# GpSimd waits for the low part of the third attention's inputs before its own work

## The chip, the cores and the metric

The kernel runs on the 8 cores of one Trainium2 chip. Each core computes two of the sixteen batches and exchanges nothing with the others. The time is that of the slowest core in microseconds on the device. A core has TensorE (matrix products; PE in the rows), VectorE (DVE), ScalarE (ACT), GpSimd (POOL) and SyncE (SP), which issues all DMAs here. Each engine works through its own list of instructions in order and waits on semaphores.

## The reference

Two transformer blocks follow each other on tokens x of 16 x 112 x 256, with a context of 16 x 375 x 192:

```
# block 1 (16 heads of 64)
x = attn(ln(x), ln(x), Wq1, Wk1, Wv1, Wo1, bo1) + x      # first attention, "a"
x = attn(ln(x), context, Wq2, Wk2, Wv2, Wo2, bo2) + x    # second attention, "b"
h = ln(x) @ Wp + bp;  a, gate = split(h)                 # feed-forward, "c"
x = a * gelu(gate) @ Wf + bf + x
# block 2 (16 heads of 16)
out = attn(x, context, Wq, Wk, Wv, Wo, bo)               # third attention, "d"
h   = ln(out)
ffn = gelu(h @ W1 + b1) @ W2 + b2                        # feed-forward, "e"
x   = x + out + ffn
```

All of it is in float32, and the third attention's input is x itself, without a layer norm.

## The kernel before

The stages a, b, c, d and e follow each other, with edges that overlap: keys and values of d, for example, are computed while b and c end. Both batches of a core (2 x 112 tokens) go through the projections together and through the attention one after the other. The order of the work on each engine is written out by hand, in `tensor_program`, `scalar_program`, `vector_program`, `pool_program` and `sync_program`; nothing is reordered.

**Products in two parts.** An operand in float32 is split into a high part, rounded to a shorter format by a copy, and a low part, the remainder (value minus high part). A product is three matmuls: high x high, high x low, low x high. `split3` (lines 213 to 223) issues for each tile of 128 the products with the inputs' high part first (lines 217, 218), then waits for the low part if one is told, and issues the products with that (line 222).

**Inputs of a projection.** `norm_turn` (line 273) turns the tokens with TensorE into PSUM. `norm_scalar` (ACT) copies them as the high part `xT_hi`, `norm_full` (DVE, line 333 for the third attention) as the full value `xT`, and `norm_lo` (DVE, line 345) subtracts: `xT_lo = xT - xT_hi`, both inputs in SBUF. It adds to the semaphore `ln_lo`, 2 in each of the rounds 0 to 3 (first attention, second attention, feed-forward, third attention).

**Weights.** The high parts are made by ACT or GpSimd, the low parts ("remainders", line 401, `w_lo` and the like) mostly by GpSimd: in `pool_program`, `lo(...)` subtracts and `hi_lo(...)` also makes the high part (line 466). W1 and W2 of the last feed-forward are done behind the third attention's inputs.

**The tokens' biases.** GpSimd adds the rows of the biases to the residual tokens while no other engine reads them. For the last one (line 495) it waits until TensorE has turned the tokens (`ln_turned`), for the first batch at 3 x 2 + 1, for the second at 3 x 2 + 2.

**The third attention.** TensorE turns the tokens, runs five matmuls on the identity (`keep_clock`), projects the queries of head group 0 (the first products that read `xT_lo`) and 1, and the last values (`d_tensor_values`, line 231), and then works through 16 steps: scores (line 1084), maximum on DVE (line 1190), exponentials on ACT (line 1202), turn (line 1099), heads (line 1117). A head group's queries leave PSUM through ACT (`d_q_hi`, line 1177) and DVE (`d_q_lo`, line 1183).

The last feed-forward begins with a layer norm whose variance power (line 271) is the next instruction on GpSimd behind W2.

Of the kernel before, what the change touches and what calls it, by code (L numbers as in the profile page):

```python
# [21 lines left out]
B = BATCHES // CORES  # L22
# [245 lines left out]
def norm_pool(nc, pool, k, r, b, n=1):  # L268

    pool.wait_ge(k.ln_step, 3 * (B * CHAIN[r] + b + n))  # L270
    nc.gpsimd.tensor_tensor(k.ln_rs[:, b:b + n], k.ln_ve[:, b:b + n], k.half[:, 0:n], ALU.pow).then_inc(k.ln_rstd, n)  # L271
# [83 lines left out]
def weight_tiles(k, w):  # L355

    if w[:2] in ("wq", "wk", "wv") and w[2] in "12":
        i = "qkv".index(w[1])
        hi, lo, raw = (k.wh1, k.wl1, k.raw1) if w[2] == "1" else (k.wh2, k.wl2, k.raw2)
        width = INNER if w[2] == "2" else 512 if w[1] == "v" else 256  # L360
        at = width * "abcd".index(w[3]) if w[3:] else 0
        c = slice(at, at + width)
        return ("wv1" if w[:3] == "wv1" else w), hi[i][:, :, c], lo[i][:, :, c], raw[i][:, :, c]
    if w[:2] == "wp":
        c = slice(512 * int(w[2]), 512 * (int(w[2]) + 1))
        return "wp", k.wph[:, :, c], k.wpl[:, :, c], k.wp_raw[:, :, c]
    name, half = (w[:-1], "ab".index(w[-1])) if w[-1] in "ab" else (w, 0)
    tiles = {"wo2": (k.woh2, k.wol2, k.wo2_raw), "wk3": (k.wkh3, k.wkl3, k.wk3_raw), "wv3": (k.wvh3, k.wvl3, k.wv3_raw),
             "wf": (k.wfh, k.wfl, k.wf_raw), "w1": (k.w1h, k.w1l, k.w1_raw), "w2": (k.w2h, k.w2l, k.w2_raw),
             "wq3": (k.wqh3, k.wql3, k.wq3_raw)}[name]  # L370
    if name == w:
        return name, *(t[:, :, :] for t in tiles)
    if name == "w1":
        return name, *(t[:, :, FF // 2 * half:FF // 2 * (half + 1)] for t in tiles)
    return name, *(t[:, 4 * half:4 * half + 4, :] for t in tiles)
# [13 lines left out]
def weight_lo(eng, k, w, done):  # L389
    eng.wait_ge(k.hi_pool if w in POOL_HI else k.w_hi, HI[w])  # L390
    if w[:3] == "ctx":
        b = int(w[3])
        eng.tensor_tensor(k.ctxT[:, b, 1, :], k.ctx_raw[:, b, 0, :], f32(k.ctxT[:, b, 0, :]), ALU.subtract
                          ).then_inc(k.ctx_lo, 1)
        eng.wait_ge(k.ctx_lo, b + 1)
        eng.tensor_tensor(k.ctxT[CR:128, b, 2, :], k.ctx_raw[CR:128, b, 1, :], f32(k.ctxT[CR:128, b, 2, :]), ALU.subtract
                          ).then_inc(done, 1)
        eng.wait_ge(done, LO[w])
        return
    _, hi, lo, raw = weight_tiles(k, w)  # L400
    eng.tensor_tensor(lo, raw, f32(hi), ALU.subtract).then_inc(done, 1)  # L401
# [47 lines left out]
def pool_program(nc, pool, k):  # L449
    nc.gpsimd.memset(k.half[:, :], -0.5).then_inc(k.half_set, 1)  # L450
    nc.gpsimd.memset(k.ident[:, :], 0.0).then_inc(k.ident_set, 1)
    pool.wait_ge(k.ident_set, 1)
    nc.gpsimd.affine_select(out=k.ident[:, :], in_=k.ident[:, :], compare_op=ALU.not_equal, fill=1.0, base=0,
                            pattern=[[-1, 128]], channel_multiplier=1).then_inc(k.ident_set, 1)

    pool.wait_ge(k.half_set, 1)
    norm_pool(nc, pool, k, 0, 0, B)

    def lo(*names):
        for w in names:  # L460
            weight_lo(nc.gpsimd, k, w, k.lo_pool)

    def hi_lo(w):
        load, hi, _, raw = weight_tiles(k, w)
        pool.wait_ge(k.loaded[load], 16)
        nc.gpsimd.tensor_copy(hi, raw).then_inc(k.hi_pool, 1)
        lo(w)

    def add_row(r, row):

        for b in range(B):
            pool.wait_ge(k.ln_normed, B * r + b + 1)
            nc.gpsimd.tensor_tensor(k.x[:, b, :], k.x[:, b, :], k.rows[:, row, :], ALU.add).then_inc(k.x_biased, 1)

    lo("wq1a", "wk1a", "wv1a", "wv1b", "ctx0", "wk2")
    pool.wait_ge(k.loaded["rows"], 16)
    add_row(0, 0)
    lo("wv2", "wq2")
    pool.wait_ge(k.a_av, 2 * B)
    nc.gpsimd.memset(k.b_P[:, :, S:SP], 0.0).then_inc(k.pad2_set, 1)  # L480
    norm_pool(nc, pool, k, 1, 0, B)
    add_row(1, 1)
    lo("ctx1", "wo2a", "wo2b")
    lo("wk3", "wv3", "wp0", "wp1", "wp2", "wp3", "wfa", "wfb")
    norm_pool(nc, pool, k, 2, 0)
    pool.wait_ge(k.b_norm, B_STEPS)
    hi_lo("wq3")
    pool.wait_ge(k.b_av, U * B)
    nc.gpsimd.memset(k.d_P[:, :, :, S:SP].rearrange("p q j n -> p (q j) n"), 0.0).then_inc(k.pad3_set, 1)
    norm_pool(nc, pool, k, 2, 1)  # L490
    add_row(2, 2)
    d_pool_value_biases(nc, pool, k)
    for b in range(B):
        pool.wait_ge(k.ln_turned, 3 * B + b + 1)
        nc.gpsimd.tensor_tensor(k.x[:, b, :], k.x[:, b, :], k.rows[:, 4, :], ALU.add).then_inc(k.x_biased, 1)
    lo("w1a", "w1b")
    hi_lo("w2a")
    hi_lo("w2b")
    for b in range(B):
        norm_pool(nc, pool, k, 4, b)  # L500
    for b in range(B):
        pool.wait_ge(k.x_biased, 3 * B + b + 1)
        pool.wait_ge(k.y_rows, b + 1)
        nc.gpsimd.tensor_tensor(k.x[:, b, :], k.x[:, b, :], k.y[:, b, :], ALU.add).then_inc(k.x_biased, 1)
# [661 lines left out]
def d_pool_value_biases(nc, pool, k):  # L1166

    pool.wait_ge(k.loaded["bv"], 16)
    pool.wait_ge(k.x_done, 2 * B)
    for b in range(B):  # L1170
        ins = nc.gpsimd.tensor_copy(k.d_v[:, b, :, :, 1, :], k.bv[:, :, :].unsqueeze(1).to_broadcast([ST, NS, H, DL]))
        ins.then_inc(k.bv_set, 1)
# [487 lines left out]
def program(nc, a, out):  # L1660
    with ExitStack() as ctx:
        k = Core()
        place(nc, k)
        k.psum = ctx.enter_context(nc.psum_tensor("banks", [128, 8, 512], F32))
        k.bank = [k.psum[:, i, :] for i in range(8)]
        semaphores(nc, ctx, k)

        block = ctx.enter_context(nc.Block(no_gpsimd_drain=True))

        @block.sync  # L1670
        def _(sp):
            sync_program(nc, sp, k, a, out)

        @block.gpsimd
        def _(pool):
            pool_program(nc, pool, k)

        @block.scalar
        def _(act):
            scalar_program(nc, act, k)  # L1680

        @block.vector
        def _(dve):
            vector_program(nc, dve, k)

        @block.tensor
        def _(pe):
            tensor_program(nc, pe, k)
# [64 lines left out]
```

## Time and profile before

| | us |
|---|---|
| median of 3 runs | 228.08 (226.62 to 228.09) |
| the profiled execution | 227.62 |
| its span on the slowest core | 225.8 |
| spans of the eight cores | 219.9 to 225.8 |
| busy on that core: PE, PEld | 204.5, 169.9 |
| busy: ACT, DVE, POOL | 144.9, 143.1, 76.0 |
| share of PE in the chain that ended last | 67% |

The span runs from a core's first to its last instruction; what lies around it (1.8 us here) is in the time too. A row of a timeline gives the start from the span's begin, the duration, the engine, the line of the kernel and the instruction with output and inputs; in square brackets stands how long the engine had been idle before it and what it waited for. The granted clock is that share of TensorE's full speed which the chip gave it: 1.00 is 2.4 GHz and 0.50 is 1.2 GHz.

### The profile page before, as it was taken

Reading aid. Unit: us, or ns where it says so; the run is one execution under the profiler, and the core shown is the slowest. Engines: PE = TensorE matmul, PEld = TensorE weight load, DVE = VectorE, ACT = ScalarE, POOL = GpSimd, SP = SyncE. Lnnn points to the kernel's source line nnn. Section 1 sums busy time; section 2 is a strip of 40 time slices with the busy share of each in tenths; the row PEclk is TensorE's granted clock in tenths of the full one; section 3 lists DMA queues with packets and bytes.
Section 4 is the critical chain, followed back from the end, with each engine's and each line's share of the span. In section 5 each row is a group of like instructions: output and inputs, shape, how many; then the busy total and the mean of one; then the engine's idle time right before and its main releaser. Section 6 shows DMA issues by size and latency. Waiting matters only on the chain.

```text
span 225.8 us, 4628 instructions; the slowest of 8 cores (219.9 to 225.8 us)
## 1 busy us (share of the span) xinstructions
PE 204.5 (91%) x1738; PEld 169.9 (75%) x1738; DVE 143.1 (63%) x297; ACT 144.9 (64%) x401; POOL 76.0 (34%) x56
## 2 busy tenths in 40 slices
PE   7767899689999999999999998899749999998894
PEld 6666977577887878687787887899647677777893
DVE  3645357861357998976968857624665887596532
ACT  2544959694366988976966766434315998586761
POOL 2401986507260356554700065000597000000400
PEclk9999589999999999999999999999976999999999
DMA  4899999940200005000004500000000000000001
GB/s 127 203 255 337 283 283 380 316 174 3 90 3 0 3 0 187 3 0 3 0 3 141 232 3 1 3 1 0 3 0 0 0 3 3 1 4 0 0 3 41
DMA packets 5282, 17.46 MB, mean 77 GB/s; under 512 B 606, under 2 KB 3228, under 8 KB 3980
## 3 DMA queue, kind: packets, MB, share of 16 engines
q1 hardware_dynamic: 5260, 17.17, 23.9%
q8 instruction: 14, 0.23, 0.4%
q14 instruction: 8, 0.07, 0.1%
HBM read 16.93 MB, written 0.23 MB: 76 GB/s over the span
## 4 chain that ended last, share of the span: by engine, by line
PE 67%; DVE 9%; ACT 7%; DMA 6%; issue 5%; SPq 3%; POOL 1%; DVEq 0%; ACTq 0%; POOLq 0%
PE banks L231 14%; PE banks L217 8%; PE banks L222 8%; PE banks L218 7%; DMA wv_raw<-in_wv 6%; PE banks L779 5%; PE banks L765 4%; PE banks L1084 4%; PE banks L751 4%; PE banks L1099 4%; PE banks L600 3%; DVE xT_lo L345 3%; SPq L408 3%; ACT a_probs L637 2%; PE banks L1117 2%
## 5 line engine op out<-in xcount | busy, mean ns | idle before, releaser
L271 POOL TENSOR_TENSOR ln_rstd<-ln_var_eps,minus_half 112x1 f32<-112x1 f32 (+1 forms) x6 | 3.8, 638 | 54.3 <-DVE ln_var_eps L257 54.3
L231 PE MATMUL banks<-ctxT,wk_hi 128*128 128x378 f32 x60 | 18.7, 366 | 1.4 <-ACT a_probs L637 1.1
L843 ACT ACTIVATE b_probs<-banks,b_neg_max 112x375 f32<-112x375 f32 x32 | 18.1, 572 | 2.8 <-DVE b_neg_max L831 2.6
L1202 ACT ACTIVATE d_probs<-banks,d_neg_max 112x375 f32<-112x375 f32 x32 | 18.1, 573 | 2.1 <-DVE d_neg_max L1190 1.8
L854 DVE TENSOR_SCALAR b_probs<-b_probs,b_rsums 112x375 f32<-112x375 f32 x32 | 17.2, 579 | 0.6
L217 PE MATMUL banks<-xT_hi,wq_hi 128*128 128x224 f32 x40 | 12.2, 327 | 5.2 <-ACT a_q L606 3.8
L1190 DVE TENSOR_REDUCE d_neg_max<-banks 112x2 f32<-112x750 f32 x16 | 14.9, 937 | 3.3 <-PE banks L1084 2.8
L231 PE MATMUL banks<-wv_hi,ctxT 128*126 128x512 f32 (+1 forms) x54 | 16.8, 371 | 0.0
L401 POOL TENSOR_TENSOR wv_lo<-wv_raw,wv_hi 128x1024 fp32r<-128x1024 f32 (+2 forms) x4 | 10.5, 2639 | 15.0 <-ACT wv_hi L386 15.0
L831 DVE TENSOR_REDUCE b_neg_max<-banks 112x2 f32<-112x750 f32 x16 | 14.9, 931 | 0.3 <-PE banks L751 0.2
L217 PEld LDWEIGHTS banks<-xT_hi,wq_hi 128*128 128x128 f32 x40 | 8.8, 220 | 7.2 <-issue 4.9
L803 ACT ACTIVATE b_k_hi<-banks 128x378 fp32r<-128x378 f32 x16 | 7.9, 491 | 9.2 <-PE banks L231 9.2
L231 PEld LDWEIGHTS banks<-ctxT,wk_hi 128*128 128x128 f32 x60 | 9.9, 188 | 5.0 <-issue 3.2
L231 PE MATMUL banks<-ctxT,wk_lo 128*128 128x378 f32 x40 | 13.4, 336 | 0.0
L222 PE MATMUL banks<-xT_lo,wq_hi 128*128 128x224 f32 x40 | 9.2, 316 | 4.6 <-DVE xT_lo L345 4.6
L637 ACT ACTIVATE a_probs<-banks,a_neg_max 112x112 f32<-112x112 f32 x32 | 11.0, 378 | 3.5 <-DVE a_neg_max L627 3.5
L808 DVE TENSOR_TENSOR b_k_lo<-banks,b_k_hi 128x378 fp32r<-128x378 f32 x16 | 8.8, 549 | 6.5 <-ACT b_k_hi L803 6.5
L231 PE MATMUL banks<-wv_lo,ctxT 128*126 128x512 f32 (+1 forms) x36 | 12.9, 364 | 0.0
L779 PE MATMUL banks<-b_probsT,b_v 126*64 126x112 f32 x192 | 12.7, 267 | 0.1
L765 PE MATMUL banks<-ident,b_probs 112*126 112x112 f32 x96 | 12.6, 267 | 0.0
L1099 PE MATMUL banks<-ident,d_probs 112*126 112x112 f32 x96 | 12.3, 264 | 0.2 <-DVE d_probsT L1221 0.2
L1099 PEld LDWEIGHTS banks<-ident,d_probs 112*126 112x126 f32 x96 | 9.4, 140 | 3.9 <-issue 3.7
(173 smaller groups left out, 645.7 us busy)
## 6 DMA issues: line engine op xcount, KB each, us to landing
wv_raw<-in_wv SPq DMA_DIRECT2D x2, 1024.0 KB, 15.3
wp_raw<-in_wp SPq DMA_DIRECT2D x1, 2048.0 KB, 18.9
w_raw<-in_w SPq DMA_DIRECT2D x2, 1024.0 KB, 6.4
wk_raw<-in_wk SPq DMA_DIRECT2D x5, 256.0 KB, 5.5
wq_raw<-in_wq SPq DMA_DIRECT2D x4, 256.0 KB, 5.6
wk_raw<-in_wk SPq DMA_DIRECT2D x1, 1024.0 KB, 15.0
wo<-in_wo SPq DMA_DIRECT2D x1, 1024.0 KB, 19.5
wq_raw<-in_wq SPq DMA_DIRECT2D x1, 1024.0 KB, 21.6
```

The lines of the kernel that those rows point to most:

```text
L217: nc.tensor.matmul(out, wh(t), xh(t), start=start and t == 0, stop=False)
L218: nc.tensor.matmul(out, wl(t), xh(t), start=False, stop=False)
L222: ins = nc.tensor.matmul(out, wh(t), xl(t), start=False, stop=stop and t == kt - 1)
L231: ins = nc.tensor.matmul(out, c if turned else w, w if turned else c, start=(i == 0), stop=(i == len(passes) - 1))
L637: ins = nc.scalar.activation(k.a_P[:, p, j, u, :], k.bank[2 * p + j][0:N, u * N:(u + 1) * N], ACT.Exp, bias=k.a_nm[:, p, j, u:u + 1], accu ...
L765: ins = nc.tensor.transpose(k.bank[4 + j][0:ST, s * N:(s + 1) * N], k.b_P[:, 2 * (w % B_BUFS) + j, ST * s:ST * (s + 1)], k.ident[0:N, 0:N])
L779: ins = nc.tensor.matmul(k.bank[6][64 * j:64 * j + 64, 0:N], k.b_v[:, s, h * DH:(h + 1) * DH], k.b_PT[:, w % 2, j, s * N:(s + 1) * N], sta ...
L831: nc.vector.tensor_reduce(k.b_nm[:, p, :], k.psum[0:N, 2 * p:2 * p + 2, 0:S], AX.X, ALU.max, negate=True).then_inc(k.b_max, 1)
L843: nc.scalar.activation(k.b_P[:, 2 * (w % B_BUFS) + j, 0:S], k.bank[2 * p + j][0:N, 0:S], ACT.Exp, bias=k.b_nm[:, p, j:j + 1], accum_out=k. ...
L854: ins = nc.vector.tensor_scalar(at, at, k.b_rc[:, p, j:j + 1], None, ALU.mult)
L1099: ins = nc.tensor.transpose(k.bank[4 + j][0:ST, s * N:(s + 1) * N], k.d_P[:, i % 2, 2 * half + j, ST * s:ST * (s + 1)], k.ident[0:N, 0:N])
L1202: nc.scalar.activation(k.d_P[:, i % 2, 2 * half + j, 0:S], k.bank[2 * half + j][0:N, 0:S], ACT.Exp, bias=k.d_nm[:, half, j:j + 1], accum_o ...
```

## The change

GpSimd gets one wait more, for `ln_lo` at 4 x 2 = 8, ahead of the two additions of the biases. With it everything that follows in its program waits too: W1's remainders, and W2's high parts and remainders.

```diff
--- before.py
+++ after.py
@@ -490,6 +490,7 @@
     norm_pool(nc, pool, k, 2, 1)
     add_row(2, 2)
     d_pool_value_biases(nc, pool, k)
+    pool.wait_ge(k.ln_lo, 4 * B)
     for b in range(B):
         pool.wait_ge(k.ln_turned, 3 * B + b + 1)
         nc.gpsimd.tensor_tensor(k.x[:, b, :], k.x[:, b, :], k.rows[:, 4, :], ALU.add).then_inc(k.x_biased, 1)
```

## Rows read from the trace of the kernel before

**Rows 1.** The cores: span and mean granted TensorE clock.

```profile
core 0: 225.8 us, clock 0.970
core 2: 225.5 us, clock 0.970
```

**Rows 2.** Chain that ended last, core 0: start, us, what.

```profile
161.75 5.16 DVE xT_lo L345
...
170.08 1.23 PE banks L1084 x12
...
171.34 0.95 DVE d_neg_max L1190
```

**Rows 3.** Timeline of DVE, core 0, 161 to 178 us.

```profile
161.75 5.14 DVE L345 TENSOR_TENSOR xT_lo<-xT,xT_hi 128x448 fp32r<-128x448 f32 x1
168.23 0.45 DVE L1183 SCALAR_TENSOR_TENSOR d_q_lo<-banks,bq_scaled,d_q_hi 128x224 fp32r<-128x224 f32 x1 [1.34 <-ACT d_q_hi L1177]
169.51 0.45 DVE L1183 SCALAR_TENSOR_TENSOR d_q_lo<-banks,bq_scaled,d_q_hi 128x224 fp32r<-128x224 f32 x1 [0.83 <-ACT d_q_hi L1177]
171.34 1.79 DVE L1190 TENSOR_REDUCE d_neg_max<-banks 112x2 f32<-112x750 f32 x2 [1.38 <-PE banks L1084]
...
177.76 0.94 DVE L1190 TENSOR_REDUCE d_neg_max<-banks 112x2 f32<-112x750 f32 x1 [0.22 <-PE banks L1084]
```

**Rows 4.** Timeline of POOL, core 0, 160 to 203 us.

```profile
160.40 1.41 POOL L495 TENSOR_TENSOR x_tokens<-x_tokens,bias_rows 112x256 f32<-112x256 f32 x2 [18.87 <-PE banks L285]
161.76 4.65 POOL L401 TENSOR_TENSOR w_lo<-w_raw,w_hi 128x1024 fp32r<-128x1024 f32 x2
166.35 1.44 POOL L466 CAST w_hi<-w_raw 128x1024 fp32r<-128x1024 f32 x1
167.87 2.36 POOL L401 TENSOR_TENSOR w_lo<-w_raw,w_hi 128x1024 fp32r<-128x1024 f32 x1
...
171.29 2.38 POOL L401 TENSOR_TENSOR w_lo<-w_raw,w_hi 128x1024 fp32r<-128x1024 f32 x1
202.38 0.55 POOL L271 TENSOR_TENSOR ln_rstd<-ln_var_eps,minus_half 112x1 f32<-112x1 f32 x1 [28.71 <-DVE ln_var_eps L257]
```

**Rows 5.** Timelines of PE and of ACT (167.75), core 0, 162 to 177 us.

```profile
162.10 0.27 PE L218 MATMUL banks<-xT_hi,wq_lo 128*128 128x224 f32 x1
166.94 0.77 PE L222 MATMUL banks<-xT_lo,wq_hi 128*128 128x224 f32 x2 [4.57 <-DVE xT_lo L345]
...
170.01 0.67 PE L1084 MATMUL banks<-d_k_hi,d_q_hi 32*112 32x378 f32 x4
...
176.96 0.42 PE L1084 MATMUL banks<-d_k_hi,d_q_hi 32*112 32x378 f32 x2
...
167.75 0.45 ACT L1177 ACTIVATE d_q_hi<-banks,bq_scaled 128x224 fp32r<-128x224 f32 x1 [6.13 <-PE banks L222]
```

**Rows 6.** Stretches: length; PE, PEld, DVE, ACT, POOL busy; PEclk; DMA share; GB/s.

```profile
14.00:16.00 2.00, 0.71 (x6) 0.56 (x6) 0.86 (x2) 1.52 (x4) 0.00 (x0) 1.00 0.87 283
22.00:24.00 2.00, 0.85 (x4) 0.88 (x5) 0.00 (x0) 2.00 (x5) 2.00 (x1) 0.70 1.08 374
167.00:168.00 1.00, 1.00 (x5) 1.00 (x6) 0.00 (x0) 0.25 (x1) 0.92 (x2) 0.50 0.00 0
173.00:174.00 1.00, 0.98 (x10) 0.82 (x11) 0.22 (x2) 1.00 (x4) 0.67 (x1) 1.00 0.00 0
```

**Rows 7.** Timelines of DVE, then of POOL (7.86, 38.25), core 0, before 45 us.

```profile
8.92 0.69 DVE L345 TENSOR_TENSOR xT_lo<-xT,xT_hi 128x448 fp32r<-128x448 f32 x1
...
40.77 2.50 DVE L647 TENSOR_TENSOR a_probs<-a_probs,a_rsums 112x448 f32<-112x448 f32 x1
...
44.39 0.62 DVE L647 TENSOR_TENSOR a_probs<-a_probs,a_rsums 112x448 f32<-112x448 f32 x1
...
7.86 1.27 POOL L401 TENSOR_TENSOR wk_lo<-wk_raw,wk_hi 128x512 fp32r<-128x512 f32 x1 [0.28 <-ACT wk_hi L386]
...
38.25 4.54 POOL L401 TENSOR_TENSOR wv_lo<-wv_raw,wv_hi 128x2048 fp32r<-128x2048 f32 x1 [2.24 <-ACT wv_hi L386]
```

## The prediction

> **What bounds the kernel now.** I read five views in this order.
>
> First the cores. The time is that of the slowest core, and [rows 1] shows two that are nearly level, core 0 (225.8 us, mean granted clock 0.970) and core 2 (225.5 us, 0.970). Whatever is gained must be gained on both. I work on core 0.
>
> Then the chain of waits [rows 2]. The third attention's input is turned by TensorE, scaled by DVE and ACT, and split into a high and a low part. The low part, `xT_lo` of line 345, is on the chain from 161.75 us for 5.16 us. Behind it stands TensorE until 170.08, the first scores, and the first maximum of DVE at 171.34. So every microsecond that `xT_lo` takes is a microsecond of the kernel.
>
> Then DVE by time [rows 3] against GpSimd by time [rows 4]. `xT_lo` starts at 161.75 and takes 5.14 us, to 166.89. The same instruction of the same shape took 0.69 us in the first round, and another two-input DVE instruction of 448 elements, `a_probs` at 44.39, took 0.62 us with GpSimd idle [rows 7]. What runs on GpSimd in the 5.14 us? The second of the two bias additions ends at 161.81 (160.40 + 1.41), and W1's two remainders run without a gap from 161.76 for 4.65 us, to 166.41. `xT_lo` ends 0.48 us after them. I looked for the same pattern elsewhere: `a_probs` at 40.77 took 2.50 us and ended at 43.27, which is 0.48 us after GpSimd's `wv_lo` (38.25 + 4.54 = 42.79), and the `xT_lo` of the first round ended at 9.61, 0.48 us after `wk_lo` (7.86 + 1.27 = 9.13) [rows 7]. My reading: a DVE instruction with two inputs in SBUF stands still while a GpSimd instruction that began earlier runs, and does its own work when that ends. The 5.14 us are 4.66 us of standing still and 0.48 us of work.
>
> Then TensorE by time [rows 5] and the granted clock in stretches [rows 6]. TensorE has issued the four products of the high part by 162.37 (162.10 + 0.27) and then has nothing for 4.57 us, since its next two matmuls read `xT_lo`. From 166.94 its pace is half of what it was: the granted clock of 167 to 168 is 0.50, that is 1.2 GHz, and only in 173 to 174 it is 1.00 again, 2.4 GHz. The fall comes behind the 4.57 us without a matmul. The standstill thus costs twice, once as idle time and once more as half pace behind it.
>
> **The change part by part.** One wait is added on GpSimd, in front of the two bias additions. Nothing is removed, no other engine's instructions change, and no DMA moves.
>
> *The first bias addition starts later.* It waited for the third turn of the tokens (160.40) and now waits for the count of `xT_lo`. A semaphore handover on this path takes about 0.05 us (166.89 to 166.94), so it starts about 0.05 us after `xT_lo` has ended.
>
> *`xT_lo` loses its standstill.* GpSimd had been idle for 18.87 us before 160.40 [rows 4], so with the wait nothing of it runs beside `xT_lo`. I take 0.62 us, of the row with GpSimd idle; the upper bound is 0.69 us, of the first round, which was held a little [rows 7]. It ends at 162.37 instead of 166.89. **Term one: 4.52 us** (4.45 by the other row). TensorE ends its four products at 162.37 and can go on at 162.42, after 0.05 us instead of 4.57.
>
> *The clock stays at 2.4 GHz.* From the end of `xT_lo` to the first maximum there are now 171.34 - 166.89 = 4.45 us. At full clock: TensorE issues from 166.94 to 170.01 in 3.07 us thirteen matmuls (two of the first head group's queries, six of the second's, five of the values) before the scores, all at 0.50, so half of that, 1.54 us. The other path to the scores is no longer: the pair of 0.77 us halved is 0.39, then ACT 0.45 and DVE 0.45 [rows 3, 5] and three handovers of 0.05, 1.44 us. From the start of six scores to their maximum a later step at full clock needs 0.80 us (176.96 to 177.76) [rows 3, 5]. Together 0.05 + 1.54 + 0.80 = 2.39 us. **Term two: 4.45 - 2.39 = 2.06 us.** Its bounds: nothing, if the clock falls anyway; 3.0 us, if the whole stretch at 0.50 from 166.94 to 173 were halved on the path. I take 2.06 because behind the first maximum the path runs over ACT (exponentials, query parts, exponentials), which the clock doesn't touch, and TensorE only has to be ahead of it: twelve more query matmuls at full pace are done in half the time and long before ACT needs them.
>
> *GpSimd's chain is pushed later.* The additions, W1's remainders, and W2's copies and remainders ran from 160.40 to 173.67 (171.29 + 2.38), 13.27 us, in which the first copy of W2 took 1.44 us, while `xT_lo` finished beside it. I don't count on that copy becoming shorter. From 162.42 the chain ends at 175.7. Queued behind it is only the variance power of the last layer norm, which comes at 202.38 after 28.71 us of idling [rows 4]; 6.6 us earlier is 195.8, still 20 us later than 175.7. The readers of W1 and W2 come behind that norm. The second user, the last addition of the tokens, is at the end. Cost: nothing, covered by those 20 us. If they were gone, the cost would be at most the push of 2.0 us.
>
> *What runs beside the pushed chain.* Now DVE's query remainders and the first maxima fall under it. Two of these remainders (168.23 and 169.51) ran while GpSimd computed `w_lo` (from 167.87) and took 0.45 us each, and two maxima took 1.79 us together from 171.34 under another `w_lo`, against 0.94 for one without [rows 3, 4]. They read PSUM and at most one SBUF tensor. Cost: nothing; the bounds are in the third rival.
>
> Here the Trainium skill is weighed. "SBUF — State Buffer", section "Who interferes with whom", says that VectorE and GpSimd share a port pair as an exclusive lock, that the first to start holds it for its whole instruction, and that a VectorE instruction with two SBUF inputs takes part. By that rule `xT_lo` would have been let in at the end of the first of W1's remainders, half way through the 4.65 us, and term one would be about 2.2 us and the sum about 4.3 us; the trace let it in only behind both, and the measured 5.14 us decides.
>
> *Sum.* 4.52 + 2.06 = 6.6 us. The profiled execution took 227.62 us (225.8 us of span and 1.8 us around it), so **221.0 us**. Its time is 0.46 us below the median of the three timed runs, 228.08; made from the median the result would be 221.5.
>
> **The rivals.**
>
> *The standstill goes, the clock falls all the same (0.14).* With queries and scores quicker, TensorE waits for ACT's exponentials soon after, and that could bring the clock down. For: the clock was 0.70 in 22 to 24, where TensorE was busy for 0.85 of 2 us. Against: in 14 to 16 it was busy for 0.71 of 2 us and the clock stayed 1.00 [rows 6], and the waits that I expect are below 1 us. Then only term one is left: 227.62 - 4.52 = 223.1 us.
>
> *The change doesn't touch the cause (0.05).* It would be so if `xT_lo` stood still for another reason, or if the count waited for were reached earlier. Each round adds two to it, eight are waited for, and the fourth round's come with `xT_lo` itself; and the end at 0.48 us behind a GpSimd instruction, three times, speaks for GpSimd. Time: 227.6 us.
>
> *GpSimd's pushed chain shuts DVE out at the query remainders (0.03).* It would begin at 162.42, and DVE's first query remainder at about 163.4 would be held as `xT_lo` was, and what follows it too, to the end of the chain at 175.7. The first maximum would then come no earlier than 175.7 instead of 171.34: 4.4 us lost, 232.0 us. It decides as soon as a remainder or a maximum under the chain takes over 3 us. Against it are the four instructions of 0.45 and about 0.9 us named above. If DVE got in at each boundary between instructions, it would be a wash.
>
> *The gain is partly given back by a later wait (0.04),* 224 to 226 us. From 176 us on TensorE is at its limit, so I see no place for it, and give it little.
>
> **How the numbers follow.** The forecast has 0.74. The range 219.6 to 223.8 takes in, below, the forecast with the larger bound for the clock (227.62 - 4.52 - 3.0 = 220.1) and half a microsecond for the lower run (226.62 against 227.62), and above the first rival with the 0.46 us between the profiled run and the median (223.6). Outside lie the three other rivals, 0.12, and a few in a hundred of the first two. About 1% (2.3 us) is what a measurement of this kernel can tell from no change. Faster by more: 0.74 + 0.14 and nearly all of the part given back, 0.91. Within 1%: 0.06. Slower by more: 0.03.
>
> **What would show it.** Right: `xT_lo` of the third attention at 0.6 to 0.7 us, the first bias addition of GpSimd behind its end, a granted clock of 1.00 in the ten microseconds behind, 2.3 to 2.5 us from its end to the first maximum instead of 4.45, `w_lo` still 2.3 us each, query remainders of 0.45 us, and the last variance power about 6.6 us earlier. Wrong: a long `xT_lo` although GpSimd is idle; a clock of 0.50 behind it; a DVE instruction of several microseconds beside `w_lo`; TensorE idling in the last layer norm for longer than now, which would be a gain given back.

## The result: slower, with the standstill gone

The change makes the kernel slower, by about 1%. Five executions took 228.6 to 235.1 us, median 231.17, against a median of 228.08 of the kernel before; the ratio is 1.012, with an interval of 1.006 to 1.018. I had forecast 221.0 us. (The ratios leave out the executions that count as disturbed, and the counts of cores in the experiments leave out only three, of values_late, before_fill3 and dense_in_step6, in which all four cores of one die show a clock of 0.81 to 0.88; the medians are of all executions.)

The profiled execution took 231.17 us. Cores of the changed kernel, span and mean granted clock:

```profile
core 0: 229.4 us, clock 0.918
...
core 2: 225.9 us, clock 0.932
core 3: 216.3 us, clock 0.992
core 4: 215.1 us, clock 0.997
...
core 6: 227.0 us, clock 0.932
```

In [rows 1] the slowest cores stood at a clock of 0.970. Now five cores are at 215 to 218 us, below the shortest span that the kernel before showed (219.9 in its profiled execution, 219.1 in the 41 that ran beside the experiments), and three at 226 to 229 with a clock of 0.92 to 0.93. The change did what was expected on five cores, and something else on three.

DVE and GpSimd on core 4, one of the five (timeline: start, duration, engine, line, instruction, in brackets the idle time before and its releaser):

```profile
157.38 0.63 DVE L345 TENSOR_TENSOR xT_lo<-xT,xT_hi 128x448 fp32r<-128x448 f32 x1
159.06 0.45 DVE L1184 SCALAR_TENSOR_TENSOR d_q_lo<-banks,bq_scaled,d_q_hi 128x224 fp32r<-128x224 f32 x1 [1.06 <-ACT d_q_hi L1178]
...
160.55 1.78 DVE L1191 TENSOR_REDUCE d_neg_max<-banks 112x2 f32<-112x750 f32 x2 [0.36 <-PE banks L1085]
...
158.09 1.43 POOL L496 TENSOR_TENSOR x_tokens<-x_tokens,bias_rows 112x256 f32<-112x256 f32 x2 [20.92 <-DVE xT_lo L345]
159.47 4.70 POOL L401 TENSOR_TENSOR w_lo<-w_raw,w_hi 128x1024 fp32r<-128x1024 f32 x2
...
168.66 2.36 POOL L401 TENSOR_TENSOR w_lo<-w_raw,w_hi 128x1024 fp32r<-128x1024 f32 x1
191.59 0.55 POOL L271 TENSOR_TENSOR ln_rstd<-ln_var_eps,minus_half 112x1 f32<-112x1 f32 x1 [20.57 <-DVE ln_var_eps L257]
```

`xT_lo` takes 0.63 us where [rows 3] had 5.14. GpSimd starts behind it, its chain ends at 171.02, and 20.57 us pass before its next instruction. From the end of `xT_lo` (158.01) to the first maximum are 2.54 us instead of 4.45. From the start of `xT_lo` to the end of the span core 4 needs 57.7 us, core 0 of the kernel before needed 64.05: 6.3 us gained.

Core 0 is the comparison that matters. Up to 165 us it does the same as core 4, 0.02 to 0.03 us earlier. Stretches of core 0 of the changed kernel (length; busy PE, PEld, DVE, ACT, POOL; granted clock; DMA share; GB/s):

```profile
161.00:162.00 1.00, 1.00 (x10) 0.85 (x8) 1.00 (x2) 0.50 (x2) 1.00 (x2) 1.00 0.00 0
162.00:163.00 1.00, 0.17 (x3) 0.17 (x4) 0.31 (x1) 1.00 (x6) 1.00 (x1) 1.00 0.00 0
...
165.00:166.00 1.00, 1.00 (x10) 0.65 (x6) 0.79 (x2) 1.00 (x5) 0.92 (x2) 0.86 0.00 0
166.00:167.00 1.00, 1.00 (x8) 0.74 (x6) 0.81 (x2) 0.99 (x4) 1.00 (x1) 0.50 0.00 0
...
180.00:190.00 10.00, 10.00 (x86) 7.25 (x84) 5.77 (x9) 4.67 (x15) 0.00 (x0) 0.50 0.01 2
```

and of core 4, where the same four microseconds leave the clock at 1.00:

```profile
162.00:163.00 1.00, 0.17 (x3) 0.14 (x4) 0.33 (x1) 1.00 (x6) 1.00 (x1) 1.00 0.00 0
...
166.00:167.00 1.00, 0.93 (x8) 0.60 (x8) 0.77 (x3) 1.00 (x5) 1.00 (x1) 1.00 0.00 0
```

Ahead of the fall TensorE has a hole. Core 0, TensorE by time:

```profile
161.65 0.39 PE L222 MATMUL banks<-xT_lo,wq_hi 128*128 128x224 f32 x2
162.86 0.42 PE L1085 MATMUL banks<-d_k_hi,d_q_hi 32*112 32x378 f32 x2 [0.83 <-ACT d_probs L1203]
```

The queries of head groups 2 and 3 are done at 162.0, and the third step's scores wait 0.83 us for ACT's exponentials of the first. In the kernel before that hole doesn't exist, since TensorE reached the place at half pace and was still busy: its scores of the same step start right behind the queries.

```profile
173.68 0.42 PE L1084 MATMUL banks<-d_k_hi,d_q_hi 32*112 32x378 f32 x2
```

Once the clock is at 1.2 GHz it stays there through most of the stage, 34 us on core 0 (to 199.8 us) and 27 us on cores 2 and 6 (to 191.7 and 192.9). On core 0 it comes back while TensorE runs the output projection of the first batch (line 1143), on cores 2 and 6 at the end of the step in which it turns the widened sums (line 1133). The last maxima of the stage, core 0, then core 4:

```profile
203.30 0.94 DVE L1191 TENSOR_REDUCE d_neg_max<-banks 112x2 f32<-112x750 f32 x1
188.96 0.94 DVE L1191 TENSOR_REDUCE d_neg_max<-banks 112x2 f32<-112x750 f32 x1
```

That makes a fall cost 14.3 us on core 0; on cores 2 and 6 (42.6 us from the end of `xT_lo` to that maximum, against 30.95 on core 4) it costs 11.7. With a fall on 12 of 40 cores in the five executions (3, 2, 4, 1 and 2 of eight), and the slowest core being the time, every execution met at least one.

### The profile page after: what moved, and what is told of

The parts are those of the page before. It is cut to its first block, busy times and chain, and to the rows that moved or that the text cites. A ratio compares the mean times of both kernels' runs of the same rounds, so it can differ in the third digit from the quotient of the medians.

```text
span 229.4 us, 4629 instructions; the slowest of 8 cores (215.1 to 229.4 us)
## 1 busy us (share of the span) xinstructions
PE 214.3 (93%) x1738; PEld 176.3 (77%) x1738; DVE 140.2 (61%) x297; ACT 144.8 (63%) x401; POOL 76.0 (33%) x56
## 4 chain that ended last, share of the span: by engine, by line
PE 69%; DVE 9%; ACT 7%; DMA 5%; issue 5%; SPq 3%; POOL 1%; DVEq 0%; POOLq 0%; ACTq 0%
PE banks L231 13%; PE banks L217 7%; PE banks L1085 7%; PE banks L1100 6%; PE banks L222 6%; PE banks L218 6%; DMA ctx_raw<-in_ctx 5%; PE banks L780 5%; PE banks L766 4%; PE banks L752 4%; SPq L408 3%; PE banks L601 3%; PE banks L1118 3%; DVE a_probs L648 2%; ACT a_probs L638 2%
## 5 line engine op out<-in xcount | busy, mean ns | idle before, releaser
L1214 ACT ACTIVATE d_probsT<-banks 126x336 f32<-126x336 f32 x16 | 7.2, 451 | 17.4 <-PE banks L1100 17.4
L1100 PE MATMUL banks<-ident,d_probs 112*126 112x112 f32 x96 | 17.9, 344 | 0.2 <-DVE d_probsT L1222 0.2
L1100 PEld LDWEIGHTS banks<-ident,d_probs 112*126 112x126 f32 x96 | 13.7, 187 | 5.1 <-issue 2.8
L1222 DVE COPY d_probsT<-banks 126x336 f32<-126x336 f32 x16 | 8.1, 504 | 12.5 <-PE banks L1100 12.5
L780 PEld LDWEIGHTS banks<-b_probsT,b_v 126*64 126x64 f32 x192 | 9.4, 136 | 3.4 <-issue 2.2
L217 PE MATMUL banks<-xT_hi,wq_hi 128*128 128x224 f32 x40 | 10.9, 298 | 0.9 <-ACT a_q L607 0.4
```

The lines of the kernel that those rows point to most:

```text
L217: nc.tensor.matmul(out, wh(t), xh(t), start=start and t == 0, stop=False)
L780: ins = nc.tensor.matmul(k.bank[6][64 * j:64 * j + 64, 0:N], k.b_v[:, s, h * DH:(h + 1) * DH], k.b_PT[:, w % 2, j, s * N:(s + 1) * N], sta ...
L1100: ins = nc.tensor.transpose(k.bank[4 + j][0:ST, s * N:(s + 1) * N], k.d_P[:, i % 2, 2 * half + j, ST * s:ST * (s + 1)], k.ident[0:N, 0:N])
```

## The experiments

I count a core as fallen when its mean clock over the span is under 0.955. In 41 executions of the kernel before, which ran beside the experiments, that was none of 328 cores. Such a count misses a fall that is cut short. G is the theory that the hole does it, P that GpSimd's work beside the first steps does it, R that the clock falls there at random. Each product of the identity shows as two records in the rows.

**Filling the hole.**

```diff
         if w == 1:
             d_tensor_queries(nc, pe, k, 2)
             d_tensor_queries(nc, pe, k, 3)
+            keep_clock(nc, k, 5, 3)
```

> The change, and behind the queries of head groups 2 and 3 three products of the identity with itself (0.23 us each) are issued by TensorE into a PSUM bank that nobody reads, so that 0.7 of the 0.83 us are filled in which it waited for ScalarE's exponentials. Theory G (this gap, met at full pace, brings the clock down to 1.2 GHz on some cores, and the steps that follow are too light to bring it back): no core shows a mean clock under 0.97 any more, all eight spans lie at 214 to 221 us, the time is 219 to 222 us. Theory P (the GpSimd work that now runs beside the first steps brings it down) and theory R (it falls at random in this stage, whatever TensorE does): one to four cores of each execution still show a mean clock of 0.91 to 0.95 and spans of 225 to 233 us; time 229 to 232 us.

No core of 48 fell. 221.79 us (220.7 to 222.55), 0.974 of the kernel before (0.969 to 0.979). TensorE of core 0, and the stretch behind:

```profile
163.21 0.84 PE L1259 MATMUL banks<-ident 128*128 128x128 f32 x6
164.20 0.42 PE L1085 MATMUL banks<-d_k_hi,d_q_hi 32*112 32x378 f32 x2 [0.15 <-ACT d_probs L1203]
```

```profile
166.00:167.00 1.00, 1.00 (x10) 0.73 (x11) 0.78 (x3) 1.00 (x4) 0.92 (x2) 1.00 0.00 0
```

Three products, for 0.7 us in which TensorE had nothing to do, take away the whole loss, and the time is 0.8 us above what the change alone was forecast to give. From the start of `xT_lo` to the end of the span the eight traced cores need 57.6 to 57.7 us, as the five do that didn't fall with the change alone, so the products cost nothing there. GpSimd's work runs beside the first steps here as well (0.92 us of 166 to 167). G holds; R is out.

**Is it GpSimd?** The change, and behind its wait another:

```diff
     pool.wait_ge(k.ln_lo, 4 * B)
+    pool.wait_ge(k.d_exp, 16)
```

> The change, with a further wait on GpSimd until the eighth step's exponentials are done, so that its additions and W1's and W2's work don't run beside the first steps of the third attention. Theory G: TensorE's gap of 0.83 us stays, so the clock still falls on some cores, 228 to 233 us. Theory P: the clock stays at 1.00 on all cores until then, 219 to 222 us. Both: xT_lo stays at 0.62 us, and GpSimd's work is done before the last layer norm.

Core 6 of the profiled execution, with GpSimd idle (POOL is the fifth engine column):

```profile
164.00:165.00 1.00, 0.24 (x3) 0.06 (x1) 0.52 (x1) 1.00 (x5) 0.00 (x0) 1.00 0.00 0
...
167.00:168.00 1.00, 1.00 (x8) 0.55 (x7) 0.52 (x2) 1.00 (x4) 0.00 (x0) 0.54 0.00 0
```

The clock falls without GpSimd, and in fill3 it stays up with it, so P is out. The time, 234.3 us, is worse than expected for a reason that I had walked into: GpSimd's work now met another DVE instruction, the widening of the sums. DVE and GpSimd of core 0:

```profile
177.87 5.87 DVE L1230 COPY d_rsums_wide<-d_rsums 112x512 f32<-112x512 f32 x1
...
177.44 1.43 POOL L497 TENSOR_TENSOR x_tokens<-x_tokens,bias_rows 112x256 f32<-112x256 f32 x2 [37.73 <-ACT d_probs L1204]
178.81 4.64 POOL L401 TENSOR_TENSOR w_lo<-w_raw,w_hi 128x1024 fp32r<-128x1024 f32 x2
```

It took 0.43 us in the kernel before. TensorE stood still behind it, for 5.4 us on seven cores and 3.0 on core 6, and those seven lost their clock for 10.2 us (mean clock 0.962 to 0.977). Core 6 alone had lost it at the first steps (0.926). Ten of the 40 cores of the five executions have 0.934 or less, which by these figures is an estimate of the cores that fell at the first steps, close to the change's 12.

**The hole without the change.** The kernel before, its first standstill filled (`split3` got two arguments for it):

```diff
+    if fill:
+        keep_clock(nc, k, 7, fill)        # 18, in the first query product alone
     if lo_ready:
         pe.wait_ge(*lo_ready)
```

> The kernel before, without the change's wait, but with 18 identity products between the high and the low part of the first query product, so that TensorE is busy for 4.1 of the 4.57 us in which it waited for xT_lo. xT_lo itself stays at 5.14 us. Theory G: the clock doesn't fall at 166 us, TensorE comes to the first steps at full pace, meets the gap of 0.83 us there, and the clock falls later on some cores in some executions, just as with the change: single cores at 0.91 to 0.95, time 229 to 235 us; cores on which it does not fall end 2.1 us earlier than before. Theory P: GpSimd's work ends 2 us earlier than with the change but still runs beside the first steps, so no clear statement. Theory R: as before, 228 us, or less by up to 2.1 us.

24 of 48 cores fell, 237.94 us (236.4 to 241.8), more of both than I expected. Core 2:

```profile
160.00:164.00 4.00, 4.00 (x38) 3.96 (x36) 4.00 (x1) 0.00 (x0) 4.00 (x2) 1.00 0.00 0
...
169.00:170.00 1.00, 0.47 (x6) 0.47 (x6) 0.24 (x1) 1.00 (x5) 0.92 (x1) 1.00 0.00 0
...
173.00:174.00 1.00, 1.00 (x7) 0.69 (x6) 0.51 (x1) 1.00 (x4) 0.00 (x0) 0.50 0.00 0
```

```profile
169.53 0.42 PE L1086 MATMUL banks<-d_k_hi,d_q_hi 32*112 32x378 f32 x2 [0.82 <-ACT d_probs L1204]
```

TensorE is busy through `xT_lo`'s standstill but for 0.56 us, the clock stays at 1.00, and then the same hole brings it down. So the new wait has no part in the fall: two different ways to let TensorE come to the first steps at full pace both bring it.

**Both filled.** That kernel with the three products of the first experiment as well.

> The kernel before (no wait on GpSimd, xT_lo at 5.14 us) with both stretches of TensorE filled with identity products: 18 while it waits for xT_lo, 3 behind the queries of head groups 2 and 3. Theory G: the clock stays at 1.00 on all cores, and against the kernel before only the price of the half pace is gone: 227.9 - 2.1 = 225.8 us, 224.8 to 226.6; against the change with 3 products (221.8 us) the standstill of xT_lo shows by itself, 4.0 to 4.5 us. If the fall had another cause than the gap: single cores at a mean clock of 0.91 to 0.94, 235 us and more as with the first stretch filled alone.

None of 80 cores fell, 225.30 us against 227.43, ratio 0.990 (0.986 to 0.994). On core 0 it is 62.3 us from the start of `xT_lo` to the end of the span. With 64.05 before and 57.6 in fill3 this splits the gain: 1.75 us for the half pace, 4.7 us for the standstill. The other cores say the same (62.2 to 62.3 here, 57.6 to 57.7 in fill3), but for three cores of the kernel before, 63.5 to 63.8, whose clock was down for 3.4 us and not 6.8: there the half pace cost less. Core 0 of both_filled:

```profile
159.10 5.18 DVE L347 TENSOR_TENSOR xT_lo<-xT,xT_hi 128x448 fp32r<-128x448 f32 x1
```

**How much filling, and where.** One product instead of three:

> The change with one identity product in the gap instead of three, so that about 0.6 of the 0.83 us stay without a matmul. Theory G with a graded effect: fewer falls than the change has by itself (12 of 40 cores in 5 executions), more than none: 1 to 10 of 48, time 221 to 231 us, with single executions at either end. If any product there were enough: none, 221 to 222 us. If only three do it: 12 to 18 of 48, 229 to 232 us.

4 of 48 fell; 228.21 us, between 219.0 and 233.0, where no execution with a fall was under 226.8. One core fell in each of four executions out of six. The idle time left was 0.60 us, and the count lies between none and the change's 12 of 40, so the effect looks graded; 4 against 0 of 48 is thin evidence by itself. Three products ahead of the first scores instead:

```diff
     d_tensor_values(nc, pe, k, 5)
+    keep_clock(nc, k, 5, 3)
     for w in range(D_STEPS):
```

> The change with the same three identity products, but ahead of the first scores, where TensorE has no gap. The gap of 0.83 us behind the queries stays as long as it was, and the first scores come 0.7 us later. Theory G: the clock falls on some cores as with the change, 229 to 234 us. If three products more anywhere near were enough (more work in all): no core falls, 222 to 223 us.

7 of 32 fell, 232.16 us; the hole is still there (0.82 to 0.84 us). More work ahead of the hole doesn't help; behind it, it was not tried. The products work in the hole. Real work in the hole, the product of the last values and ACT's copy of it:

```diff
     d_tensor_queries(nc, pe, k, 1)
-    d_tensor_values(nc, pe, k, 5)
...
             d_tensor_queries(nc, pe, k, 3)
+            d_tensor_values(nc, pe, k, 5)
```

> The change, with the product of the last values (five matmuls, 0.6 us, and ScalarE's copy of it) moved from in front of the first scores to behind the queries of head groups 2 and 3, so that real work fills most of the gap and the first scores start 0.1 to 0.6 us earlier. Theory G: the idle time there falls from 0.83 to 0.3 us or less, the clock stays at 1.00 on nearly all cores, 219 to 222 us. Theories P and R: falls on one to four cores as with the change, 228 to 232 us.

2 of 40 fell, so the median (226.85, of 220.8 to 238.5) says little, and the three executions without a fall took 220.8, 220.9 and 223.1. Of the hole 0.24 us remain, but 0.25 and 0.18 us follow it, and 0.35 us stand ahead of the first scores. It is a half success: nearly as good as the identity products, and not safe.

**The products without the change.**

> The kernel before with the three identity products alone, behind the queries of head groups 2 and 3. There the clock is at 1.2 GHz until about then, and TensorE hasn't got a gap. Theory G: they help nothing, and cost at most their own 0.7 us: 227.4 to 228.4 us, no core under a mean clock of 0.955. A gain here would mean that the products do something other than to keep the clock up behind the change's full pace.

227.32 us against 227.94, ratio 0.998 (0.993 to 1.003), no fall: they are worth something only where the clock is up.

**What keeps it down.** The change with 16 identity products in the step `w == 6`:

```diff
+        if w == 6:
+            pe.wait_ge(k.d_ql_done, MT)
+            keep_clock(nc, k, 7, 16)
```

> The change, with 16 identity products (3.7 us at 2.4 GHz, 7.5 us at 1.2 GHz) in the sixth of the sixteen steps of the third attention. The question is what keeps the clock down for 25 to 35 us once it has fallen. If the steps' own matmuls are too light to raise it and a dense stretch does: cores on which it falls at the start of the stage show 1.00 again right behind these products, at about 15 us behind xT_lo instead of 34 or 42, no core has a mean clock under 0.95, and the time is 221 + 3.7 = 225 us where nothing falls and 229 to 232 us where something does. If the clock comes back only by the stage's end whatever runs: cores with 0.90 to 0.93 and 235 us and more.

Core 0, on which it fell at 164; the products are the second row's:

```profile
170.00:172.00 2.00, 2.00 (x12) 1.33 (x10) 0.51 (x1) 1.56 (x5) 0.00 (x0) 0.50 0.00 0
172.00:177.00 5.00, 5.00 (x25) 4.92 (x24) 0.94 (x1) 0.00 (x0) 0.00 (x0) 0.50 0.00 0
177.00:178.00 1.00, 1.00 (x8) 1.00 (x8) 0.00 (x0) 0.00 (x0) 0.00 (x0) 0.68 0.00 0
178.00:179.00 1.00, 1.00 (x12) 0.93 (x10) 0.00 (x0) 0.11 (x1) 0.00 (x0) 1.00 0.00 0
```

The clock comes back while they run, and the steps behind hold it at 1.00 to the end of the stage. The same fall and return show on four of the eight traced cores (0, 4, 5 and 7), 13.6 us at 1.2 GHz on each, where the nine falls in the traces without these products last 27 to 38 us. Their mean clocks of 0.960 to 0.967 escape the count, in which one core is under 0.955. The time is 228.71 us (224.9 to 245.3). The steps can hold a clock that is up, but for 27 us and more they don't raise one that is down, though TensorE counts as busy for all of each stretch.

**How much of GpSimd's work must wait?** With the three products, the wait behind the bias additions:

```diff
-    pool.wait_ge(k.ln_lo, 4 * B)
     for b in range(B):
         ...
+    pool.wait_ge(k.ln_lo, 4 * B)
     lo("w1a", "w1b")
```

> The version with three products in the gap, but with the new wait behind the two bias additions, directly ahead of W1's remainders. The additions (0.7 us each) end at about the time at which xT_lo starts. If only W1's remainders hold xT_lo up: it stays at 0.62 to 0.75 us and the time at 221.8 us, 221 to 222.6. If an addition holds it too, it is held by at most one of them, 0.7 us, and the time is up to 222.5 us. No falls of the clock either way.

`xT_lo` 0.62 to 0.63 us, 222.26 us, ratio 0.976 (0.966 to 0.985), no fall in 32. Only W1's remainders held it; the additions end as it starts.

**Where does DVE get in?** The kernel before, the copy of W2's first half between W1's two remainders:

```diff
-    lo("w1a", "w1b")
-    hi_lo("w2a")
+    lo("w1a")
+    ...                                   # w2a's high part
+    lo("w1b", "w2a")
```

> The kernel before, with GpSimd's copy of W2's first half (one SBUF input) put between W1's two remainders (two SBUF inputs each). Only the length of xT_lo is asked for. Theory L (DVE gets in only where GpSimd's next instruction is not another two-input one that is already waiting): it gets in at the copy, behind the first remainder, and takes 2.3 + 0.5 = 2.8 to 2.9 us instead of 5.14. Theory M (it gets in at the second boundary between instructions whatever stands there): behind the copy, 2.3 + 1.0 + 0.5 = 3.8 to 3.9 us. Theory N (it is held for all of the chain until both remainders are done): 6.1 to 6.3 us.

One execution, 226.02 us. DVE and GpSimd of core 0:

```profile
159.90 2.86 DVE L345 TENSOR_TENSOR xT_lo<-xT,xT_hi 128x448 fp32r<-128x448 f32 x1
...
159.92 2.36 POOL L401 TENSOR_TENSOR w_lo<-w_raw,w_hi 128x1024 fp32r<-128x1024 f32 x1
162.21 1.45 POOL L499 CAST w_hi<-w_raw 128x1024 fp32r<-128x1024 f32 x1
```

2.85 or 2.86 us on all eight cores, as theory L had it: DVE got in at the boundary in front of a copy, and in [rows 4] not at the one between two remainders. The copy paid 0.4 us (1.45 instead of 1.04).

## Why the prediction was wrong

- **What bounds the kernel:** right. The 5.14 us were GpSimd's, and `xT_lo` was on the path of every core.
- **Term one, 4.52 us:** right in mechanism and about in size, 4.5 us by the row and 4.7 us from end to end (both_filled against fill3).
- **GpSimd's chain pushed later, at no cost:** right. The chain took 12.93 us with 20.57 us to spare, query remainders kept 0.45 us and the pair of maxima 1.78.
- **Term two, "the clock stays at 2.4 GHz":** this is the step that failed. Where the clock did stay it was worth 1.9 us at the first maximum (2.54 against my 2.39 us) and 1.75 from end to end, near the 2.06 predicted. But it didn't stay on three cores in ten (12 of 40), and there 11.7 to 14.3 us were lost. I had given the term the bounds "nothing" and 3.0 us, and excluded a loss without a reason.
- **The first rival** named the right mechanism, a wait for the exponentials that brings the clock down, with a chance of 0.14, and mispriced it. It gave 223.1 us, as if a fall cost only what it had cost before. There the fall came in front of the query and value products, which use all 128 rows of the array, and the clock was up again 3.4 to 6.8 us later. Here it comes behind them, in front of steps under which it stays down for 27 to 34 us: 12 to 14 us lost. The waits were below 1 us, as I had said there; their shortness didn't protect.
- **The row that I used against it** (a stretch with 0.71 of 2 us busy and a clock of 1.00, [rows 6]) was one core at one moment. Core 0 and core 4 show that the same work does and doesn't bring the clock down. One row can't exclude such a fall, and a chance per core has to be turned into one for the slowest of eight: if each core keeps its clock with a chance of 0.7, all eight do with 0.7 to the eighth power, 0.06 (an estimate that takes the cores as independent).

The Trainium skill ("TensorE: Matmul & The Clock Gate", "Part 1: The HAM clock gate") says that a hardware monitor sets the clock by how busy the array has recently been. The fill experiments agree, with 0 of 48 cores against 12 of 40. Read as the profile's busy time it doesn't fit: core 0 was busy for 10.00 of 10 us from 180 to 190 and stayed at 0.50, and the measurement decides. The Trainium skill's rule in "SBUF — State Buffer", "Who interferes with whom", that the lock lasts for one whole instruction, holds in copy_between (2.86 us) and not across two remainders in a row (5.14 us).

## What to carry to other kernels

Before a stall is removed, look at what the engine runs into behind it, and at what pace: a stall that cost the clock may have sat in front of the very work that brought it back. A faster TensorE waits longer for the other engines, and a wait of under one microsecond in front of a light stage can be worth filling, here with three identity products that cost nothing and turned 231.2 us into 221.8. Price a fall of the clock by the length of the light work behind it, and on eight cores by the chance that one of them meets it.

## What was not expected of the hardware

- A hole of 0.83 us with shorter ones behind brings TensorE from 2.4 to 1.2 GHz on some cores and not on others with the same instructions at the same distances: 12 of 40 with the change, 24 of 48 with the first stretch filled, and none of four in copy_between, whose cores 2, 4, 5 and 7 met it at full pace. What decides between them, and why the shares differ, stays open.
- The third attention's steps keep TensorE busy for all of a stretch by the profile and still leave it at 1.2 GHz for 27 to 38 us. 16 products on all 128 rows raise it while they run, on core 0 5.6 us after they start.
- A DVE copy from SBUF to SBUF with a single input (`d_rsums_wide`) was held as well, for 5.87 us instead of 0.43.
- GpSimd let DVE in between a two-input instruction and a copy, and not between two two-input instructions that follow each other. Why stays open.
